# Logits kept inside the last head sum, rows normalised on ScalarE, combining in pieces: one change to a language-model block on Trainium2

## The chip, the core and the metric

The kernel runs on one core of a Trainium2 chip: TensorE (PE; its weight loads are PEld), VectorE (DVE), ScalarE (ACT), GpSimd (POOL) and SyncE (SP), with sixteen DMA engines. Each engine works through its own queue in order and waits on semaphores. The metric is the device time of one execution in microseconds: the median of the runs.

## The reference

One block of a language model on 8 sequences of 2048 tokens, D = 128, in fp32:

```python
h = pe[tokens]                                  # a table of 1250 rows
h = h + mlstm(layernorm(h))                     # 8 heads of 32, chunked recurrence
xf = layernorm(h)
probs = softmax(xf @ Wr.T + br)                 # 8 experts
top2_prob, top2_idx = top_k(probs, 2)
o = gelu(xf @ W1[e] + b1[e]) @ W2[e] + b2[e]    # hidden width 256
h = h + sum over the two chosen experts of top2_prob * o
```

The mLSTM part projects up, convolves over 4 taps, makes q, k, v and two gates, and runs the heads with a decaying state from chunk to chunk; its output is gated and projected down.

## The kernel before

Work is cut into steps of 4 sequences x 128 tokens: 16 chunks x 2 groups of sequences, 32 steps in all. A `Step` has a chunk `c`, a group `g` and a running number `n`. Every engine has its own function with a `slot(st)` for a step, and the calls in it are that engine's order, written out by hand; engines meet only by semaphores. Up to four steps are in work at once: in `slot(st)`, `nx` is the next step, `pv`, `pp` and `ppp` the one, two and three before.

**Mixer.** TensorE begins a slot with `turn_x(nx)` (transposes of the next step's up-projected rows into two PSUM banks), then `project_qk`, `turn_h` and `turn_og` of the step before, `turn_k`, `project_vg(nx)`, two halves of `score`, `turn_gates(nx)`, and `attend` for four sequences, with `turn_xn(pp)` and `route(pp)` (the router's logits) inside the last. The second half of `turn_x` uses the bank in which the router's logits were made, so it waits for `top_steps`, which `keep_logits` raises on VectorE. VectorE's slot: `convolve(nx)`, `gate_output(pv)` (this makes `y_s`, from `turn_h`'s result), `weigh_k`, `bias_gates(nx)`, `find_top(ppp)`, `normalise_rows(pp)`, `choose(ppp)`, `weigh_scores` (eight heads, each needs the weights that ScalarE made), `gate_rows(nx)`, `decay_state`, `sum_heads` for four sequences, `keep_logits(pp)`, `normalise`. ScalarE's slot: `begin_conv`, `exp_weights` in pieces, `keep_q`, `keep_k`, `silu_x`, `keep_v`, `exp_gates`, weights of heads 2 to 5, `log_gates`, `exp_top`, weights of heads 6 and 7, `exp_rows`, `keep_xn`. GpSimd: `scale_rows(pp)` (a power, which gives 1/std), `scatter_rows` (8 indirect DMAs that put normalised rows into the experts' slots in DRAM), gathers of the next rows, and `mask` once the decay rows have landed by DMA. `normalise_rows` waits for the scatter of two steps earlier, as that reads the same buffer `xn`.

**Experts.** Rows are placed in three batches (56, 56 and 40 tiles of 256 rows, 152 in all), each tile of one expert. For tile i, TensorE does `expand(i)`, `turn_tile(i + 1)` and `contract(i - 1)`; VectorE `keep_tile(i + 1)` (`tile_xT`), `pick_w1(i + 2)` and `bias_expert(i - 1)`; ScalarE `bend(i)` (Gelu) and the store of a finished tile. Every fourth tile, TensorE and VectorE load the next four expert numbers into registers with `experts`, which also checks them. The router's work for the last three steps is strewn over the first 23 tiles.

**Combining.** Once all tiles of a batch are stored and `move_slots` has told where rows went, GpSimd's `fetch` gathers the two expert rows of each token of a step (8 indirect DMAs into one of four buffers; it waits for the combine of four steps earlier). `combine` on VectorE adds them to h, weighted: eight instructions, in two rounds. Beside the tiles that is done from tile 68 on (`COMBINE`), every fifth tile, ahead of `keep_tile`, for `BESIDE` = 17 steps; the other 15 come after the tile loop. SyncE loads h for it and stores the outcome (`load_h1`, `store_out`), and loads the tiles' rows.

## Time and profile before

| what | us |
|---|---|
| median of 3 runs | 1853.24 (1850.73 to 1856.35) |
| the profiled execution | 1843.65 |
| its span, first to last instruction | 1841.9 |
| TensorE, VectorE, ScalarE, GpSimd busy | 1483.3, 1349.3, 804.9, 933.8 |
| granted TensorE clock, mean over the span | 0.929 of full speed |

Busy times are sums over the whole span. The stages have different limits, so they are read by stage: a wait that ends a chain in one stage says more than the busy share of an engine. A row of the timeline has its start, its duration, engine, line and operation, and in brackets the idle time of the engine ahead of it with what ended it ("issue": nothing that the profile shows).

### The profile page before, as it was taken

What the parts mean: (1) busy time and instruction counts of PE and PEld (TensorE: products, weight loads), DVE (VectorE), ACT (ScalarE), POOL (GpSimd) and SP (SyncE); (2) the same over time, 40 slices, a digit from 0 to 9 for tenths busy, and PEclk for the clock granted to TensorE, in tenths of its full rate; (3) what the DMA queues carried; (4) which work ended last, traced back from release to release, by engine and by line L of the source; (5) the groups of instructions that cost most, each with busy time, mean ns of one, the idle gap of its engine ahead of it and who ended that gap; (6) DMA issues with size and microseconds to landing.
All of it is one profiled execution on the core that took longest, in us unless ns stands there. A gap on an engine that the chain in (4) does not pass through costs nothing. (4 is left out here: it accounts for less than half of the span.)

```text
span 1841.9 us, 34400 instructions
## 1 busy us (share of the span) xinstructions
PE 1483.3 (81%) x10581; PEld 1217.5 (66%) x10581; DVE 1349.3 (73%) x4380; ACT 804.9 (44%) x2047; POOL 933.8 (51%) x882
## 2 busy tenths in 40 slices
PE   3488989999899997989998999888788988888300
PEld 1277767777677786677776777776677877777200
DVE  4268888888888888888888888898656555555512
ACT  1256455554555544555545555445233333333100
POOL 0232365544566455455546555455431067656776
PEclk8689999999999999999999999999889999999755
DMA  2532322333223333223332233343234466665632
GB/s 78 165 102 88 127 96 101 113 119 127 93 103 114 112 133 115 94 101 112 110 138 95 100 112 110 119 134 94 65 109 131 129 182 200 179 185 174 178 105 80
DMA packets 151296, 222.00 MB, mean 121 GB/s; under 512 B 23847, under 2 KB 128333, under 8 KB 147021
## 3 DMA queue, kind: packets, MB, share of 16 engines
q1 hardware_dynamic: 98317, 123.80, 19.7%
q0 software_dynamic: 30912, 76.07, 14.1%
q10 hardware_dynamic: 21888, 19.93, 3.2%
q8 instruction: 89, 1.46, 0.3%
q14 instruction: 90, 0.74, 0.1%
HBM read 159.24 MB, written 60.48 MB: 119 GB/s over the span
## 5 line engine op out<-in xcount | busy, mean ns | idle before, releaser
L1605 POOL TENSOR_SCALAR_AFFINE_SELECT decay<-decay 128x2048 f32<-128x2048 f32 x64 | 127.0, 2004 | 463.6 <-DMA decay<-stab_dram 463.6
L1649 POOL DMA_INDIRECT expert_rows<-slot_out,out_slots x256 | 246.6, 963 | 186.3 <-DMA slot_out<-tile_out 78.5
L1617 POOL DMA_INDIRECT slot_in<-xn,slot_i x256 | 271.8, 1062 | 131.4 <-issue 73.9
L1473 ACT ACTIVATE decay<-decay,cols 128x128 f32<-128x128 f32 x1024 | 308.4, 387 | 18.1 <-POOL decay L1605 18.0
L735 PE MATMUL bank<-v,decay 128*128 128x132 f32 x2048 | 286.9, 288 | 9.9 <-DVE decay L1014 9.9
L735 PEld LDWEIGHTS bank<-v,decay 128*128 128x128 f32 x2048 | 259.6, 198 | 16.2 <-DVE decay L1014 13.9
L1542 ACT ACTIVATE hidden<-bank,w_now 128x256 f32<-128x256 f32 x304 | 128.6, 471 | 254.6 <-PE bank L863 246.4
L863 PE MATMUL bank<-tile_xT,w_now 128*128 128x256 f32 x608 | 165.6, 396 | 31.6 <-DVE tile_xT L1305 30.9
L1014 DVE TENSOR_TENSOR decay<-bank,decay 128x512 f32<-128x512 f32 x256 | 162.1, 683 | 10.6 <-ACT decay L1473 9.1
L870 PE MATMUL bank<-w_all,hidden 128*128 x1216 | 167.1, 281 | 1.4 <-ACT hidden L1542 1.4
L1588 POOL DMA_INDIRECT x_rows<-table_x,ids_T x132 | 126.0, 955 | 72.2 <-issue 39.9
L870 PEld LDWEIGHTS bank<-w_all,hidden 128*128 128x128 f32 x1216 | 151.3, 195 | 4.0 <-issue 1.8
L1588 POOL DMA_INDIRECT po_rows<-table_po,ids_T x128 | 126.5, 988 | 38.5 <-issue 38.3
L1305 DVE COPY tile_xT<-bank 128x256 f32<-128x256 f32 x152 | 64.4, 424 | 109.2 <-PE bank L854 104.0
L683 PE MATMUL bank<-wvg,xm 128*128 128x272 f32 x512 | 131.7, 412 | 11.9 <-ACT xm L1447 8.4
L708 PE MATMUL bank<-qT,kT 32*128 32x128 f32 x2048 | 130.2, 285 | 13.1 <-DVE decay L1014 11.3
L863 PEld LDWEIGHTS bank<-tile_xT,w_now 128*128 128x128 f32 x608 | 106.7, 196 | 45.5 <-DVE tile_xT L1305 35.5
L708 PEld LDWEIGHTS bank<-qT,kT 32*128 32x128 f32 x2048 | 112.0, 188 | 33.8 <-DVE decay L1014 21.6
L959 DVE SCALAR_TENSOR_TENSOR conv<-bank,taps,conv 128x512 f32<-128x512 f32 x192 | 129.4, 744 | 1.1
L1431 ACT ACTIVATE conv<-bank,taps 128x512 f32<-128x512 f32 x64 | 44.0, 691 | 188.0 <-PE bank L625 188.0
L683 PEld LDWEIGHTS bank<-wvg,xm 128*128 128x128 f32 x512 | 93.2, 194 | 44.4 <-ACT xm L1447 19.4
L641 PE MATMUL bank<-xm,wq 128*128 128x512 f32 x256 | 121.2, 618 | 0.7 <-DVE osum L1053 0.7
(177 smaller groups left out, 2708.9 us busy)
## 6 DMA issues: line engine op xcount, KB each, us to landing
decay<-stab_dram SPq DMA_DIRECT2D x32, 2048.0 KB, 7.0
tile_rows<-slot_in SPq DMA_DIRECT2D x152, 128.0 KB
slot_out<-tile_out ACTq DMA_DIRECT2D x152, 128.0 KB
h<-h_sb SPq DMA_DIRECT2D x32, 256.0 KB, 2.5
h_again<-h SPq DMA_DIRECT2D x32, 256.0 KB, 3.9
out<-out_rows SPq DMA_DIRECT2D x32, 256.0 KB, 2.6
slot_in<-xn,slot_i POOLq DMA_INDIRECT x256, 2.2
expert_rows<-slot_out,out_slots POOLq DMA_INDIRECT x256
```

The source lines that it names most:

```text
L683: last = T.matmul(OX[b % 2][:, 0:INNER + 2 * NH], xm[st.g][:, k, b * L:(b + 1) * L], wvg[:, k, :], start=k == 0, stop=k == KT - 1)
L708: one = T.matmul(SC[r][:, b * L:(b + 1) * L], kT[rows, k, b * L:(b + 1) * L], qT[rows, k, b * L:(b + 1) * L], start=True, stop=True)
L735: last = T.matmul(o[:, k * HPK * E1:(k + 1) * HPK * E1], decay[st.g][:, b * NH + k * HPK + r, 0:L], v1[st.g][:, b, k, r, :, :].rearrange(" ...
L863: T.matmul(bank[1 + t.g + 2 * k][:, 0:TR], w1_now[t.n % AHEAD][:, k * P:(k + 1) * P], tile_xT[t.g][:, :], start=True, stop=True).then_inc( ...
L870: last = T.matmul(bank[6 + t.g][:, r * P:(r + 1) * P], hidden[t.g][:, k, r * P:(r + 1) * P], w2_all[:, bass.ds(e, 1), k * D:(k + 1) * D].r ...
L959: V.scalar_tensor_tensor(at, PJ[k][:, :].rearrange("p (b t) -> p b t", b=G), taps[:, k, TAPS - 1 - by:TAPS - by], at, ALU.mult, ALU.add).t ...
L1014: V.tensor_tensor(e, SC[r][:, :].rearrange("p (b t) -> p b t", b=G), e, ALU.mult).then_inc(sd_ready, 1)
L1473: last = A.activation(e, e, ACT.Exp, bias=cols[st.g][:, 0, b * NH + h:b * NH + h + 1])
L1542: A.activation(hidden[t.g][:, k, :], bank[1 + t.g + 2 * k][:, 0:TR], ACT.Gelu, bias=w1_now[t.n % AHEAD][:, FH + k:FH + k + 1]).then_inc(ge ...
L1588: Q.indirect_dma_start(out=rows[st.g][:, b, :], out_offset=None, in_=table[:, :], in_offset=bass.IndirectOffsetOnAxis(ap=ids_T[:, st.c, at ...
L1617: Q.indirect_dma_start(out=slot_in[:, :], out_offset=bass.IndirectOffsetOnAxis(ap=slot_i[st.g][:, j:j + 1], axis=0), in_=xn[st.g][:, j % G ...
L1649: Q.indirect_dma_start(out=expert_rows[st.n % AHEAD][:, j, :], out_offset=None, in_=slot_out[0:rows, :], in_offset=bass.IndirectOffsetOnAx ...
```

## The change

The logits of step pp are copied inside the sum of the last head, between its first and second instruction, and no longer behind it. `choose` stands ahead of `normalise_rows`. `normalise_rows` on VectorE keeps one small instruction, the bias -mean/std; the four rows are then made on ScalarE (`scale_xn`), with a scale and a bias operand for each, between the weights of heads 2 to 5 and `log_gates`. The wait for the scatter moves to ScalarE with it. `add_residual` gets a wait for the rows of two steps earlier. A combine beside the tiles is cut in four: two instructions in each of four tiles, behind `keep_tile`; 16 steps are combined there instead of 17, and SyncE stores two tiles later. `experts` leaves the check of its registers out.

```diff
@@ -119,7 +119,7 @@
     TILE_SHIFT = TR.bit_length() - 1
     AHEAD = 4
     COMBINE = T0[1] + 12
-    BESIDE = (NT - 1 - COMBINE) // 5 + 1
+    BESIDE = (NT - COMBINE) // 5
     assert FK == 2 and TR == 1 << TILE_SHIFT and SLOT_ROWS < 1 << 24 and PER_CHUNK == 8 and RPT == 2
     assert BT[0] == BT[1] and BT[0] >= 48 and NT % AHEAD == 0 and T0[2] % AHEAD == 0 and BESIDE < NSTEP
 
@@ -172,6 +172,7 @@
         ln_var = sb("ln_var", [P, G])
         minus_half = sb("minus_half", [P, G])
         ln_rstd = sb("ln_rstd", [P, G])
+        ln_bias = sb("ln_bias", [P, G])
         xn = [sb(f"xn{g}", [P, G, D]) for g in range(2)]
         xnT = sb("xnT", [P, GT])
         logits = sb("logits", [P, G, NE])
@@ -391,6 +392,7 @@
         out_stored = sem2("out_stored")
         ln_steps = sem("ln_steps")
         ln_scaled = sem("ln_scaled")
+        ln_biased = sem("ln_biased")
         xn_ready = sem("xn_ready")
         xn_T = sem("xn_T")
         xn_T_kept = sem("xn_T_kept")
@@ -430,7 +432,8 @@
 
         def experts(engine, first, n):
 
-            _, values = nc.values_load_multi_w_load_instructions(schedule_row[0:1, 1, first:first + n], engines=[engine], min_val=0, max_val=NE - 1)
+            _, values = nc.values_load_multi_w_load_instructions(schedule_row[0:1, 1, first:first + n], engines=[engine], min_val=0, max_val=NE - 1,
+                                                                    skip_runtime_bounds_check_because="the expert is a count of at most NE - 1, held there by a minimum")
             return dict(zip(range(first, first + n), values))
 
         def batch_of(st):
@@ -565,7 +568,7 @@
                 n, at = divmod(i - COMBINE + 8, 5)
                 if at == 0 and 0 <= n < BESIDE:
                     load_h1(tile(n))
-                n, at = divmod(i - COMBINE - 6, 5)
+                n, at = divmod(i - COMBINE - 8, 5)
                 if at == 0 and n >= 0:
                     store_out(tile(n))
 
@@ -577,7 +580,7 @@
                         wait_dma(sp, scattered, Step(NC - 1, g), TOP * G)
                 load_tiles(first, beside)
             loaded = min((NT - 1 - COMBINE + 8) // 5 + 1, BESIDE)
-            stored = (NT - 1 - COMBINE - 6) // 5 + 1
+            stored = (NT - 1 - COMBINE - 8) // 5 + 1
             for n in range(stored, NSTEP):
                 while loaded < min(n + AHEAD, NSTEP):
                     load_h1(tile(loaded))
@@ -993,6 +996,7 @@
             def add_residual(st):
                 wait(dve, down_proj, 1, st, 1)
                 wait_dma(dve, h1_stored, st.before)
+                wait(dve, xn_ready, 1, st.before, 1)
                 V.tensor_tensor(h1_sb[st.g][:, :, :], PJ[0][:, :].rearrange("p (b d) -> p b d", b=G), po_rows[st.g][:, :, 0:D], ALU.add).then_inc(h1_summed, 1)
 
             def sigmoid_gates(st):
@@ -1091,10 +1095,8 @@
 
             def normalise_rows(st):
                 wait(dve, ln_scaled, 1, st, 1)
-                wait_dma(dve, scattered, st.before, TOP * G)
-                for b in range(G):
-                    last = V.tensor_scalar(xn[st.g][:, b, :], h1_sb[st.g][:, b, :], ln_mv[:, b, 0:1], ln_rstd[:, b:b + 1], ALU.subtract, ALU.mult)
-                last.then_inc(xn_ready, 1)
+                wait(dve, xn_ready, 1, st.prev, 1)
+                V.scalar_tensor_tensor(ln_bias[:, :], ln_mv[:, :, 0], -1.0, ln_rstd[:, :], ALU.mult, ALU.mult).then_inc(ln_biased, 1)
 
             def keep_logits(st):
                 wait(dve, logits_out, 1, st, 1)
@@ -1228,10 +1230,10 @@
                     find_top(ppp)
                 if not is_last(st):
                     bias_gates(nx, (2, 3))
+                if ppp.exists:
+                    choose(ppp)
                 if pp.exists:
                     normalise_rows(pp)
-                if ppp.exists:
-                    choose(ppp)
                 weigh_scores(st, range(0, 4))
                 if not is_last(st):
                     sigmoid_gates(nx)
@@ -1255,9 +1257,12 @@
                 sum_heads(st, 2)
                 if st.n == 8:
                     place_b1()
-                sum_heads(st, 3, lambda: parts(st))
-                if pp.exists:
-                    keep_logits(pp)
+
+                def between():
+                    if pp.exists:
+                        keep_logits(pp)
+                    parts(st)
+                sum_heads(st, 3, between)
                 normalise(st)
 
             first = Step(0, 0)
@@ -1330,26 +1335,28 @@
                     dve.wait_ge(out_slots_steps, done + 3)
                     V.tensor_tensor(out_slots[:, :, :].rearrange("p s k -> p (s k)")[:, lo:hi], slots_moved[:, 0:n], slots, ALU.add).then_inc(slots_at, 1)
 
-            def combine_first(st):
+            def combine_first(st, batches):
 
                 dve.wait_ge(expert_rows_in[st.n % AHEAD], 16 * TOP * G * (st.n // AHEAD + 1))
                 dve.wait_ge(h1_back[st.n % AHEAD], 16 * (st.n // AHEAD + 1))
                 wait(dve, combined, 1, st.prev, 1)
-                for b in range(G):
+                for b in batches:
                     last = V.scalar_tensor_tensor(mixed[:, b, :], expert_rows[st.n % AHEAD][:, b, :], probs_all[:, bass.ds(st.n, 1), b], h1_again[st.n % AHEAD][:, b, :], ALU.mult, ALU.add)
-                last.then_inc(first_added, 1)
-
-            def combine_second(st):
+                if batches[-1] == G - 1:
+                    last.then_inc(first_added, 1)
+
+            def combine_second(st, batches):
 
                 wait(dve, first_added, 1, st, 1)
                 wait_dma(dve, out_stored, st.before)
-                for b in range(G):
+                for b in batches:
                     last = V.scalar_tensor_tensor(out_rows[st.g][:, b, :], expert_rows[st.n % AHEAD][:, G + b, :], probs_all[:, bass.ds(st.n, 1), G + b], mixed[:, b, :], ALU.mult, ALU.add)
-                last.then_inc(combined, 1)
+                if batches[-1] == G - 1:
+                    last.then_inc(combined, 1)
 
             def combine(st):
-                combine_first(st)
-                combine_second(st)
+                combine_first(st, (0, 1, 2, 3))
+                combine_second(st, (0, 1, 2, 3))
 
             dve.wait_ge(schedule_in, 16 * (NB - 1))
             e = experts(mybir.EngineType.DVE, 0, AHEAD)
@@ -1362,10 +1369,11 @@
                     if i + AHEAD == T0[2]:
                         dve.wait_ge(schedule_in, 16 * NB)
                     e.update(experts(mybir.EngineType.DVE, i + AHEAD, AHEAD))
-                if i >= COMBINE and (i - COMBINE) % 5 == 0:
-                    combine(tile((i - COMBINE) // 5))
                 if i + 1 < NT:
                     keep_tile(tile(i + 1))
+                n, piece = divmod(i - COMBINE, 5)
+                if 0 <= n < BESIDE and piece < 4:
+                    (combine_first, combine_second)[piece // 2](tile(n), ((0, 1), (2, 3))[piece % 2])
                 if i + 2 < NT:
                     pick_w1(tile(i + 2), e[i + 2])
                 if i:
@@ -1481,6 +1489,13 @@
                 A.activation(row_f[:, 2, :], row_m[:, :], ACT.Exp, scale=-1.0).then_inc(row_factors, 1)
                 A.activation(row_f[:, 3, :], row_f[:, 0, :], ACT.Exp, bias=row_stab[:, L - 1:L]).then_inc(row_factors, 1)
 
+            def scale_xn(st):
+                wait(act, ln_biased, 1, st, 1)
+                wait_dma(act, scattered, st.before, TOP * G)
+                for b in range(G):
+                    last = A.activation(xn[st.g][:, b, :], h1_sb[st.g][:, b, :], ACT.Identity, scale=ln_rstd[:, b:b + 1], bias=ln_bias[:, b:b + 1])
+                last.then_inc(xn_ready, 1)
+
             def keep_xn(st, out_of=SC[3]):
                 wait(act, xn_T, 1, st, 1)
                 wait(act, logits_out, 1, st.prev, 1)
@@ -1511,6 +1526,8 @@
                     exp_gates(nx)
                 exp_weights(st, range(EARLY, MID))
                 exp_weights(st, range(MID, LATE))
+                if pp.exists:
+                    scale_xn(pp)
                 if not is_last(st):
                     log_gates(nx)
                 if ppp.exists:
@@ -1550,6 +1567,10 @@
                 bend(tile(i))
                 if i:
                     store_tile(tile(i - 1))
+                if i == 3:
+                    scale_xn(LAST.prev)
+                if i == 11:
+                    scale_xn(LAST)
                 if i == 5:
                     keep_xn(LAST.prev, PJ[1])
                 if i == 13:
```

## Rows read from the trace of the kernel before

**Rows 1.** Waits by total: engine, line, waited for: us, times, longest

```profile
POOL expert_rows L1649 <- DMA slot_out<-tile_out: 78.5, 1, 78.5
POOL expert_rows L1649 <- DVE out_rows L1347: 32.5, 8, 19.0
...
PE bank L625 <- DVE logits L1101: 48.5, 28, 4.5
...
DVE y_s L966 <- PE bank L648: 39.9, 27, 4.4
...
ACT gate_log L1463 <- DVE gate_s L1006: 25.3, 27, 2.4
...
DVE xn L1096 <- DMA slot_in<-xn,slot_i: 5.2, 3, 1.9
```

**Rows 2.** Timeline of GpSimd's gathers: start, duration, line, count, idle time before

```profile
1480.79 1.00 POOL L1649 DMA_INDIRECT expert_rows<-slot_out,out_slots  x1 [78.45 <-DMA slot_out<-tile_out]
...
1623.10 1.10 POOL L1649 DMA_INDIRECT expert_rows<-slot_out,out_slots  x1 [18.97 <-DVE out_rows L1347]
...
1724.06 1.03 POOL L1649 DMA_INDIRECT expert_rows<-slot_out,out_slots  x1 [1.41 <-DVE out_rows L1347]
...
1834.26 0.95 POOL L1649 DMA_INDIRECT expert_rows<-slot_out,out_slots  x1 [0.30 <-issue]
```

**Rows 3.** Timeline of TensorE at the start of one mixer step

```profile
614.46 0.60 PE L625 MATMUL bank<-ident,x_rows 128*128 128x128 f32 x4
616.37 0.63 PE L625 MATMUL bank<-ident,x_rows 128*128 128x128 f32 x4 [1.31 <-DVE logits L1101]
616.83 3.60 PE L641 MATMUL bank<-xm,wq 128*128 128x512 f32 x8
```

**Rows 4.** Timeline of VectorE in the same step

```profile
614.73 0.43 DVE L1053 TENSOR_TENSOR osum<-bank,inter 128x264 f32<-128x264 f32 x1 [0.91 <-PE bank L735]
...
616.03 0.19 DVE L1101 TENSOR_TENSOR logits<-bank,brb 128x32 f32<-128x32 f32 x1
...
624.34 1.41 DVE L966 SCALAR_TENSOR_TENSOR y_s<-xm,skipc,bank 128x512 f32<-128x512 f32 x2 [0.94 <-PE bank L648]
...
631.18 1.11 DVE L1096 TENSOR_SCALAR xn<-h_sb,ln_mv,ln_rstd 128x128 f32<-128x128 f32 x4
...
639.75 0.69 DVE L1014 TENSOR_TENSOR decay<-bank,decay 128x512 f32<-128x512 f32 x1 [0.20 <-ACT decay L1473]
```

**Rows 5.** Timeline of ScalarE in the same step

```profile
631.46 4.77 ACT L1473 ACTIVATE decay<-decay,cols 128x128 f32<-128x128 f32 x16
...
642.31 0.38 ACT L1480 ACTIVATE row_f<-row_stab,m_carry 32x128 f32<-32x128 f32 x1
642.60 0.29 ACT L1481 ACTIVATE row_f<-row_m 32x128 f32<-32x128 f32 x1
```

**Rows 6.** Timeline of VectorE: first, last of three long waits

```profile
746.01 0.75 DVE L966 SCALAR_TENSOR_TENSOR y_s<-xm,skipc,bank 128x512 f32<-128x512 f32 x1 [3.74 <-PE bank L648]
...
1255.34 0.75 DVE L966 SCALAR_TENSOR_TENSOR y_s<-xm,skipc,bank 128x512 f32<-128x512 f32 x1 [3.01 <-PE bank L648]
```

**Rows 7.** Line 433, experts: engine, operation, count: shortest/median/longest ns, first and last start

```profile
L433 DVEq FUSED_REGOPS  x152: 183/186/216, 1331.4 to 1700.6; - x152
...
L433 PEldq FUSED_REGOPS  x152: 146/149/165, 1334.1 to 1710.8; - x152
```

**Rows 8.** Timeline of TensorE, starts of five tiles in the tile loop

```profile
1515.80 1.03 PE L863 MATMUL bank<-tile_xT,w_now 128*128 128x256 f32 x4
...
1519.17 1.13 PE L863 MATMUL bank<-tile_xT,w_now 128*128 128x256 f32 x4 [1.23 <-DVE tile_xT L1305]
...
1521.25 1.03 PE L863 MATMUL bank<-tile_xT,w_now 128*128 128x256 f32 x4
...
1523.23 1.03 PE L863 MATMUL bank<-tile_xT,w_now 128*128 128x256 f32 x4
...
1525.90 0.38 PE L863 MATMUL bank<-tile_xT,w_now 128*128 128x256 f32 x1
```

## The prediction

> **What bounds the kernel now.** I read the waits first, grouped over the whole run, then the timeline of each stage at the place where the long waits sit. The run has three stages: 32 mixer steps, 152 expert tiles, and a tail in which only GpSimd gathers rows and VectorE combines them.
>
> The end first, since it decides what an earlier gain is worth. GpSimd fetches expert rows in 256 indirect DMAs, 8 for each of 32 steps. It can start when tile 55 is stored, and it idles 78.5 us for that [rows 1]: the first fetch is at 1480.79, the last at 1834.26 [rows 2]. Between the last two rows that bracket the tail, 1724.06 and 1834.26, lie 87 gathers without a wait, so 110.20 / 87 = 1.267 us each. All 256 take 255 x 1.267 = 323.0 us from first to last start; the trace has 353.5. The difference, 30.4, is the eight waits put down to out_rows: 32.5 us [rows 1], less the 0.3 us that every gather waits to be issued (8 x 0.3 = 2.4), 30.1. One of them, 18.97 us [rows 2], is not a combine: it stands before the first fetch of the second batch, which also needs tile 111 stored, and the combine that it needs was long done. So from the store of tile 55 on the kernel is a GpSimd stream with 30 us of holes, and 7.6 us behind it (1841.9 less 1834.26). Whatever shortens the tile loop after tile 55 counts only by these holes; whatever brings tile 55 forward counts in full.
>
> The mixer: TensorE begins a step with turn_x, whose second half waits for the logits of two steps back: 48.5 us in 28 waits [rows 1]. In the step shown, the first half starts at 614.46, the second at 616.37, the q projection at 616.83 [rows 3]. VectorE gets there late: sum of the last head at 614.73, after a wait of 0.91 us for TensorE, state, then the logits at 616.03 [rows 4]. From there VectorE runs on to y_s, where it waits for TensorE again (39.9 us in 27 waits [rows 1]; 0.94 here [rows 4]); then come gates, rows, choosing and the eight weighings, the last at 639.75, which is also when ScalarE's last weights come (a wait of 0.20 [rows 4]). VectorE and ScalarE are thus level in the second half of a step, and TensorE and VectorE alternate in the first.
>
> **The change part by part.** *Logits inside the last head sum.* The logits copy moves ahead of osum, into the 0.91 us in which VectorE waits for TensorE [rows 4]. Its input is ready there, since route stands before the last own matmuls in TensorE's queue. So it costs nothing; without that wait it would cost its 0.1 to 0.2 us. TensorE then goes straight on: first half 614.46, second 0.46 later (the second half takes 616.37 to 616.83 [rows 3]), projection at 615.38, where osum (614.73 plus 0.43) is just done. That is 616.83 - 615.38 = 1.45 us earlier. What is late next is VectorE itself: it can start y_s earlier only by what it now waits there, since the convolution ahead of it is tied to osum. So each step gains the smaller of 1.45 and its y_s wait. Of the 39.9 us, the 4.4 of the last step drop out (no turn_x), and three waits, from 3.74 to 3.01 [rows 6], are capped at 1.45: 39.9 - 4.4 - 10.0 = 25.5 in the other 23, of which some ten stand a little above 1.45 and lose about 1.3 to the cap. 24.2 + 3 x 1.45 = **28.6 us** gained over steps 4 to 30.
>
> *Rows on ScalarE.* VectorE loses four instructions of 1.11 us together [rows 4] and gets one on 128x4, 0.17 by the small ones of the step (its wait is for GpSimd's power of the step's start, long done; queued behind it are the weighings). ScalarE gets four activations between its weights of heads 2 to 5 and the logarithm of the gates. Sixteen such with one per-partition operand take 4.77 us, 0.298 each [rows 5]. The new ones have two. The second operand's price is not in the trace; the nearest is the first one's: 0.38 against 0.29 us on the same shape [rows 5], 0.09. So 0.39 each, 1.56 together; the ends are 1.19 (no price) and 1.56 plus another 0.1. ScalarE idles 25.3 / 27 = 0.94 us there for the gates' sigmoid [rows 1], which comes earlier once VectorE is relieved. So its weights of heads 6 and 7, and the last weighing that they gate, come 1.56 - 0.94 = 0.6 us later, and VectorE's 0.9 us of relief ends as a wait there. 27 steps x 0.6 = **16 us lost** (7 to 19). The relief itself buys nothing in these steps. Two steps without a y_s wait lose 0.6 each as well, 1.3.
>
> The Trainium skill (ScalarE: Activation LUTs, Rules for kernel authors) says that multiplying and adding belong on VectorE, not on ScalarE. The rows above side with it for the ordinary step; by it alone this part would be all loss, and the second rival takes that up.
>
> The wait for the scattered rows goes to ScalarE too, about 5 us later in the step, by when they have landed: VectorE's three waits, 5.2 us [rows 1], are gained. *Experts ahead of rows*: choosing no longer stands behind these; in the last step, where TensorE waits for the choice, another 1.1. The residual's new wait is for rows of two steps earlier: nothing.
>
> Mixer: 28.6 - 16 - 1.3 + 5.2 + 1.1 = **17.6 us earlier**.
>
> *Registers unchecked.* Every fourth tile TensorE and VectorE load four expert numbers and check each: a register operation of 0.15 us on TensorE and 0.19 on VectorE, 152 of each [rows 7], with an assert behind each. An ordinary tile takes 1521.25 to 1523.23, 1.98 us, with TensorE filled; the next, with a reload, 1523.23 to 1525.90, 2.67 [rows 8]. The load itself is issued while TensorE still works on queued matmuls, so without checks I expect 1.98: 0.69 a reload. Up to tile 56 there are 15; I count 12, since SyncE's padding and schedule DMAs hold up the tiles behind reloads 28 and 32, and ScalarE's two table loads hold up tile 20: 8.3. VectorE's first reload, ahead of tile 0, gives four checks, 0.9 (an estimate: 4 x 0.19 and the asserts); the rows that no longer stand in front of tile 4, 1.1. **10.3 us**; between 5, if most of the early ones hide behind the router's own chain, and 15. With the mixer the first fetch starts 27.9 us earlier, at 1452.9.
>
> *Combining in four pieces.* A block of eight stops the tile loop: the tile with it takes 1515.80 to 1519.17, 3.37 us, 1.4 more, TensorE waiting 1.23 for tile_xT [rows 8]. A piece of two, about 0.6 us, stands behind the next tile's copy, and VectorE has idle time of that order in each tile (the copy, pick and bias fill 1.1 of 1.98), so five tiles take 9.9 to 10.5 us. A fetch takes 8 x 1.267 = 10.1. Tile 111 is stored 56 tiles after tile 55: 56 x 1.98 = 111 us, while GpSimd reaches its 13th fetch after 12 x 10.1 = 121.6. It no longer waits there as long as a tile takes under 2.17 us; the combine that each fetch needs, four steps back, is earlier still. (The first fetch falls some four tiles after tile 55, so with tile 59; combine n ends with tile 71 + 5n, 26 + 9.9n us later; fetch n + 4 starts 40.4 + 10.1n later.) So all holes close: **30.1 us**. The sixteenth combine instead of the seventeenth in the loop, its load and SyncE's store two tiles later cost nothing: by the same count GpSimd is then some 15 us behind the combine it needs.
>
> The Trainium skill (SBUF — State Buffer, SBUF: two separate sides) says that a VectorE instruction with two SBUF inputs and a GpSimd one can lock each other out. Combines have two such inputs; the gathers beside them in the tail run at 1.267 us, so I take no slowing; by the rule, locked gathers would each run longer and the time would rise by 2.6 us for every 0.01 us (256 gathers).
>
> Sum against the profiled execution (1843.65 us, span 1841.9 and 1.75 around it): 17.6 + 10.3 + 30.1 = 58. 1843.65 - 58 = 1785.7. The median of the runs is 1853.24, 1.0052 of the profiled one: 1785.7 x 1.0052 = **1795 us**.
>
> **Rivals.** *The holes stay.* If pieces and their waits stretch a tile to 2.3 us, tile 111 lands at 56 x 2.3 = 129, 7 us after GpSimd wants it, and the combines fall behind by the loop's end for 14 in all: 1809. For it: VectorE's margin in a tile with a piece is only some 0.2 us. Against: the 10 us of margin at tile 111.
>
> *ScalarE becomes the mixer's bound outright.* If its four rows cost 0.49 each or its scatter wait stalls heads 6 and 7 by 1 us a step, the mixer gains nothing: 1795 + 18 = 1813. For it: the level finish of VectorE and ScalarE. Against: rows land 5 us before ScalarE asks. The rule of the Trainium skill (ScalarE: Activation LUTs, Rules for kernel authors) speaks for it.
>
> *Checks not removed, or hidden.* The register operations remain: 10 us less, 1805.
>
> *More.* ScalarE's rows at 0.3 us and all reloads counted, with TensorE losing fewer stretches of clock to its waits: another 8 + 5 + 5: 1777.
>
> *Slower.* One combine fewer runs beside the tiles. If GpSimd catches up with the combines, twelve fetches instead of eleven follow the loop: 10.1 us more, at the loop's end. It decides only if a tile takes over 2.15 us on average from tile 59 on, and it outweighs the rest only if the mixer and the reloads give nothing either: 1853 + 10 = 1863.
>
> **How the numbers follow.** The forecast, 1785 to 1805, 0.55; holes stay 0.12; ScalarE the bound 0.13; checks 0.04; more 0.10; slower 0.03; no change at all 0.03. The range takes in the bounds of the second operand, the reloads and two rivals: 1772 to 1820. Faster by over 0.3% (about what a measurement here can tell from no change) 0.94, within it 0.03, slower 0.03.
>
> **What would show it.** Right: turn_x has no wait for logits, and a step is about half a microsecond shorter; the weighings of heads 6 and 7 wait for ScalarE about 0.9 us; reload tiles at 1.98; GpSimd gathers without a hole from a first fetch at about 1453 to the end. Wrong: a hole before the 13th fetch, tiles over 2.17 us, a step no shorter than before, scatter waits on ScalarE, or a first fetch later than 1465.

## The result, and the profile after

| | forecast | measured |
|---|---|---|
| median after, us | 1795 (1772 to 1820) | 1781.53 (1780.08 to 1784.50) |
| median before beside it | 1853.24 | 1852.05 |
| ratio | | 0.9624 (95%: 0.9606 to 0.9643) |
| the profiled execution after | 1785.7 | 1784.5, span 1782.5 |

The kernel is faster by 70.5 us in medians, and by 59.15 us from one profiled execution to the other (1843.65 to 1784.5), where the sum had 58. The median lies inside the range, but 3.5 us below the 1785 to 1805 that the forecast gave its largest chance.

The waits of the changed kernel, as in [rows 1] (engine, line, what it waited for: us in total, times, longest):

```profile
POOL expert_rows L1670 <- issue: 77.4, 254, 0.3
POOL expert_rows L1670 <- DMA slot_out<-tile_out: 74.7, 2, 74.4
...
DVE decay L1018 <- ACT decay L1481: 49.8, 65, 1.8
...
PE bank L644 <- DVE osum L1057: 17.9, 8, 3.3
...
DVE y_s L969 <- PE bank L651: 15.8, 10, 4.2
```

The 48.5 us of turn_x for logits are gone, and no gather waits for a combine any more. Two waits are new in size: VectorE now waits 49.8 us for ScalarE's weights, and TensorE's q projection (L644) waits 17.9 us, eight times, for the last head sum.

The gathers, as in [rows 2] (start, duration, line, count, idle time before):

```profile
1453.71 1.00 POOL L1670 DMA_INDIRECT expert_rows<-slot_out,out_slots  x1 [74.41 <-DMA slot_out<-tile_out]
...
1574.75 0.95 POOL L1670 DMA_INDIRECT expert_rows<-slot_out,out_slots  x1 [0.30 <-issue]
...
1774.81 0.95 POOL L1670 DMA_INDIRECT expert_rows<-slot_out,out_slots  x1 [0.30 <-issue]
```

The first fetch was forecast at 1452.9. The middle row is the 13th fetch: the 18.97 us ahead of it have become 0.30. The stream has no hole, and its pace is (1774.81 - 1453.71) / 255 = 1.259 us.

The first tile's expand in the timeline of TensorE, before and after, splits the gain by stage:

```profile
1333.56 0.70 PE L863 MATMUL bank<-tile_xT,w_now 128*128 128x256 f32 x2 [2.63 <-DVE tile_xT L1305]
```

```profile
1318.25 0.48 PE L866 MATMUL bank<-tile_xT,w_now 128*128 128x256 f32 x1 [1.25 <-DVE tile_xT L1310]
```

| stretch, profiled executions | forecast gain | measured gain |
|---|---|---|
| start to first expand | 17.6 + 0.9 = 18.5 | 1333.56 - 1318.25 = 15.3 |
| first expand to first gather | 8.3 + 1.1 = 9.4 | 147.23 - 135.46 = 11.8 |
| first to last gather | 30.1 | 353.47 - 321.10 = 32.4 |

An undisturbed step after the change. ScalarE first (as in [rows 5]), then VectorE's last weighings (as in [rows 4]):

```profile
623.06 4.77 ACT L1481 ACTIVATE decay<-decay,cols 128x128 f32<-128x128 f32 x16
627.73 1.64 ACT L1496 ACTIVATE xn<-h_sb,ln_bias,ln_rstd 128x128 f32<-128x128 f32 x4
629.27 0.24 ACT L1471 ACTIVATE gate_log<-gate_s 128x64 f32<-128x64 f32 x1
629.42 0.21 ACT L1507 ACTIVATE top_e<-below_top 128x32 f32<-128x32 f32 x1
629.53 2.43 ACT L1481 ACTIVATE decay<-decay,cols 128x128 f32<-128x128 f32 x8
...
628.39 1.28 DVE L1018 TENSOR_TENSOR decay<-bank,decay 128x512 f32<-128x512 f32 x2
630.83 0.69 DVE L1018 TENSOR_TENSOR decay<-bank,decay 128x512 f32<-128x512 f32 x1 [1.16 <-ACT decay L1481]
632.00 0.69 DVE L1018 TENSOR_TENSOR decay<-bank,decay 128x512 f32<-128x512 f32 x1 [0.47 <-ACT decay L1481]
```

The rows take 1.64 us, 0.41 each (0.39 forecast). The logarithm comes without a wait, and the weighings of heads 6 and 7 wait 1.16 + 0.47 = 1.63 us for weights queued behind the rows (0.9 forecast). One sign of being wrong showed once: in the last step ScalarE waits 2.2 us for the scatter.

A step with a piece of the placing schedule looks different; TensorE and VectorE from turn_x to y_s:

```profile
682.43 1.04 PE L628 MATMUL bank<-ident,x_rows 128*128 128x128 f32 x8
685.95 5.37 PE L644 MATMUL bank<-xm,wq 128*128 128x512 f32 x8 [2.49 <-DVE osum L1057]
691.16 3.60 PE L644 MATMUL bank<-xm,wk 128*128 128x512 f32 x8
...
681.71 0.18 DVE L1103 TENSOR_TENSOR logits<-bank,brb 128x32 f32<-128x32 f32 x1
681.80 1.27 DVE L1174 TENSOR_TENSOR pad_row<-total,region_f 1x8 int32<-1x8 f32 x1
683.19 1.86 DVE L1177 TENSOR_SCALAR tiles_i<-total_up 128x8 int32<-128x8 int32 x1
685.38 0.42 DVE L1057 TENSOR_TENSOR osum<-bank,inter 128x264 f32<-128x264 f32 x1
...
695.23 1.41 DVE L969 SCALAR_TENSOR_TENSOR y_s<-xm,skipc,bank 128x512 f32<-128x512 f32 x2 [1.90 <-PE bank L651]
```

Here the logits are early, but the schedule's piece still stands ahead of osum, so the wait has only moved from turn_x to the q projection. Its eight matmuls then take 5.37 us instead of 3.65.

### The profile page after: what moved, and what is told of

It reads as the page before. It is cut to its first block and busy times, and to the rows that moved or that the text cites. A ratio compares the mean times of both kernels' runs of the same rounds, so it can differ in the third digit from the quotient of the medians.

```text
span 1782.5 us, 33885 instructions
## 1 busy us (share of the span) xinstructions
PE 1449.3 (81%) x10581; PEld 1208.2 (68%) x10581; DVE 1322.8 (74%) x4284; ACT 849.2 (48%) x2175; POOL 929.7 (52%) x882
## 5 line engine op out<-in xcount | busy, mean ns | idle before, releaser
L1018 DVE TENSOR_TENSOR decay<-bank,decay 128x512 f32<-128x512 f32 x256 | 164.9, 685 | 51.5 <-ACT decay L1481 49.8
L866 PE MATMUL bank<-tile_xT,w_now 128*128 128x256 f32 x608 | 159.7, 385 | 7.7 <-DVE tile_xT L1310 7.1
L873 PE MATMUL bank<-w_all,hidden 128*128 x1216 | 162.7, 277 | 2.2 <-ACT hidden L1559 2.2
L644 PE MATMUL bank<-xm,wq 128*128 128x512 f32 x256 | 127.6, 645 | 17.9 <-DVE osum L1057 17.9
L711 PE MATMUL bank<-qT,kT 32*128 32x128 f32 x2048 | 115.4, 284 | 2.5 <-DVE decay L1018 1.9
L1066 DVE TENSOR_TENSOR state<-bank,state_d 32x66 f32<-32x66 f32 x512 | 112.8, 220 | 5.2
L644 PE MATMUL bank<-xm,wk 128*128 128x512 f32 x256 | 115.1, 592 | 0.0
L711 PEld LDWEIGHTS bank<-qT,kT 32*128 32x128 f32 x2048 | 102.7, 187 | 15.9 <-issue 11.9
```

The lines of the kernel that those rows point to most:

```text
L644: last = T.matmul(SC[at + m][:, :], w[:, k, m * P:(m + 1) * P], xm[st.g][:, k, :], start=k == 0, stop=k == KT - 1)
L711: one = T.matmul(SC[r][:, b * L:(b + 1) * L], kT[rows, k, b * L:(b + 1) * L], qT[rows, k, b * L:(b + 1) * L], start=True, stop=True)
L866: T.matmul(bank[1 + t.g + 2 * k][:, 0:TR], w1_now[t.n % AHEAD][:, k * P:(k + 1) * P], tile_xT[t.g][:, :], start=True, stop=True).then_inc( ...
L873: last = T.matmul(bank[6 + t.g][:, r * P:(r + 1) * P], hidden[t.g][:, k, r * P:(r + 1) * P], w2_all[:, bass.ds(e, 1), k * D:(k + 1) * D].r ...
L1018: V.tensor_tensor(e, SC[r][:, :].rearrange("p (b t) -> p b t", b=G), e, ALU.mult).then_inc(sd_ready, 1)
```

## The experiments

Each part was run alone on the kernel before and taken out of the changed kernel; then ScalarE's rows and the schedule's pieces were moved. "Mixer" is the time from the start of the last weighing of step 2 to that of step 30, "holes" the idle time between gathers beyond 0.3 us each, both read from the timeline of the profiled execution. "Median step" is the median of the 28 steps between, each from last weighing to last weighing. Undisturbed steps have nearly one length, 38.13 or 38.14 us before and 37.32 or 37.33 after the change, but only six of the 28 in the changed kernel reach it. Choosing ahead of the rows was not run by itself; it goes with the rows when these are run alone, and stays when they are taken out.

| kernel | median, us | ratio to before (95%) | mixer | median step | holes |
|---|---|---|---|---|---|
| before (the trace shown) | 1852.05 | 1 | 1090.1 | 38.23 | 30.1 |
| changed | 1781.53 | 0.9624 (0.9606 to 0.9643) | 1080.3 | 37.76 | 0 |
| logits alone | 1822.86 | 0.9856 (0.9814 to 0.9898) | 1072.3 | 37.75 | 31.7 |
| rows alone | 1862.96 | 1.0081 (1.0053 to 1.0110) | 1111.9 | 38.78 | 28.3 |
| unchecked alone | 1817.62 | 0.9826 (0.9784 to 0.9868) | 1098.4 | 38.18 | 14.4 |
| pieces alone | 1827.02 | 0.9890 (0.9850 to 0.9930) | 1093.7 | 38.28 | 8.3 |
| without logits | 1823.25 | 0.9847 (0.9797 to 0.9898) | 1117.7 | 38.78 | 0 |
| without rows | 1777.31 | 0.9605 (0.9557 to 0.9653) | 1067.6 | 37.62 | 0 |
| checked again | 1807.19 | 0.9772 (0.9707 to 0.9836) | 1080.1 | 37.99 | 8.8 |
| without pieces | 1806.84 | 0.9772 (0.9721 to 0.9823) | 1077.5 | 37.95 | 19.5 |
| rows late | 1750.32 | 0.9459 (0.9429 to 0.9489) | 1045.8 | 36.48 | 0 |
| schedule behind the sum | 1772.26 | 0.9577 (0.9547 to 0.9606) | 1066.2 | 37.73 | 0 |
| both moves | 1733.84 | 0.9378 (0.9338 to 0.9418) | 1031.5 | 36.71 | 0 |

The before beside the four "without" and "checked" kernels had a median of 1851.75 us, beside the moves 1848.49, beside the four parts alone 1849.17.

**Logits alone, and taken out.**

```diff
-                sum_heads(st, 3, lambda: parts(st))
-                if pp.exists:
-                    keep_logits(pp)
+                def between():
+                    if pp.exists:
+                        keep_logits(pp)
+                    parts(st)
+                sum_heads(st, 3, between)
```

Alone:

> The kernel before with one part of the change alone: the logits are copied inside the last head sum, ahead of its second instruction. Theory of the prediction: 28.6 us of the mixer, as VectorE's wait ahead of y_s caps the gain in many steps; the rest stays, holes too: 1822 from a median of 1850. Rival: the part is worth the 40 us that undoing it costs the changed kernel: 1810.

Taken out of the changed kernel (the same lines reversed):

> The changed kernel (median 1781.5 us) with one part undone: the logits are again copied behind the last head sum; rows, combining and registers stay as changed. Theory of the prediction: the early copy is worth 28.6 us by itself, whatever else is done, so the time is about 1810, and turn_x waits 1.3 us a step for logits again. Rival: in the changed kernel ScalarE waits for GpSimd's mask at the start of most steps, so the mask's chain sets the step and TensorE's start is hidden; then the loss is confined to the third of the steps without that wait, some 10 us: 1792.

Alone it brings 26.3 us in medians, near the 28.6. Its trace has less: the mixer is 17.8 us shorter than in the trace shown, and 22.4 shorter than the mean of the four traces with the mixer of before (1094.7, worked out below). VectorE's waits for the scatter have grown meanwhile, from 5.2 us in three to 9.9 in six:

```profile
DVE xn L1096 <- DMA slot_in<-xn,slot_i: 9.9, 6, 2.0
```

Taken out it costs 41.7, and the rival that confined the loss to a third of the steps falls: undisturbed steps go from 37.33 to 38.78, the full 1.45 of TensorE's earlier start. The cap by the y_s wait, which the forecast set, does not hold here: without the early logits steps 25 and 26 take 38.78 too, and their y_s waits are 0.16 and 0. Why it does not hold beside ScalarE's rows is not shown by these runs.

**Rows alone, taken out, and late.** Taken out (the wait in `add_residual` and ScalarE's calls of `scale_xn` go as well, not printed here):

```diff
-                wait(dve, xn_ready, 1, st.prev, 1)
-                V.scalar_tensor_tensor(ln_bias[:, :], ln_mv[:, :, 0], -1.0, ln_rstd[:, :], ALU.mult, ALU.mult).then_inc(ln_biased, 1)
+                wait_dma(dve, scattered, st.before, TOP * G)
+                for b in range(G):
+                    last = V.tensor_scalar(xn[st.g][:, b, :], h1_sb[st.g][:, b, :], ln_mv[:, b, 0:1], ln_rstd[:, b:b + 1], ALU.subtract, ALU.mult)
+                last.then_inc(xn_ready, 1)
```

> The kernel before with one part alone: the rows made on ScalarE between the weights of heads 5 and 6, with experts chosen ahead of them. Theory of the prediction: the mixer loses 0.6 us a step, 17.3 in all, and gains 6.3 by waits for the scatter and by the last step, and 1.1 at tile 4: 10 us slower, 1860. Second reading, from the changed kernel with the logits put back (steps of 38.78 us against 38.13, slow steps slower still, mixer 27.6 us longer; 6 us shorter from the last step to tile 59): 22 us slower, 1872. Rival: VectorE's relief counts and the kernel is faster, 1840.

> The changed kernel with one part undone: VectorE makes the four normalised rows again, with the wait for the scatter; choosing stays ahead of them, and logits, combining and registers stay as changed. Theory of the prediction: the rows on ScalarE cost 0.6 us a step net of the relief, 16 + 1.3 us, and give back 6.3 by the scatter waits, so without them the kernel is about 11 us faster: 1770. Second reading, from the trace after: VectorE idles 1.18 us a step for the last weights and would take 0.95 of work back, so 0.2 a step, about 6 us faster less the scatter waits: 1776 to 1782. Rival: VectorE sets the step and the relief is real; four rows back cost 0.95 us in 27 steps: 1807.

Alone the rows make the kernel 13.8 us slower, 0.64 us in each undisturbed step (38.14 to 38.78): the theory's size and sign. Taken out, the mixer is 12.7 us shorter (1080.3 to 1067.6), against 17.3 - 3.3 = 14.0 forecast (of the 5.2 us of scatter waits, 1.85 lies behind step 30); but the median gains only 4.2 us, with intervals that overlap. The rest is given back behind step 30: from there to the first gather the trace has 193.5 us with the rows on ScalarE and 199.4 without, since VectorE makes them at the last step and in tiles 1 to 5.

Then only their place was changed:

```diff
                 exp_weights(st, range(MID, LATE))
-                if pp.exists:
-                    scale_xn(pp)
...
                     exp_rows(nx)
                 if pp.exists:
+                    scale_xn(pp)
                     keep_xn(pp)
```

> The changed kernel, with the four rows on ScalarE moved behind the weights of heads 6 and 7 and the row factors, just ahead of the copy of the turned rows, where ScalarE sits idle 6.0 us in the step read. Theory (ScalarE's rows cost by their place only, as VectorE's last weighings wait behind them): that wait, 1.18 us a step, falls to the 0.2 of before, an ordinary step takes 36.3 us instead of 37.3, and some 25 us go: 1756. Rival: with the rows out of the way another chain sets the step at once, the decay's mask or the turned rows that now come 1.6 us later for TensorE; then it is no better than with the rows on VectorE, 1777, or no better than the changed kernel, 1781.

31.2 us less than the changed kernel. ScalarE's timeline in this kernel:

```profile
613.72 0.26 ACT L1471 ACTIVATE gate_log<-gate_s 128x64 f32<-128x64 f32 x1
613.88 0.21 ACT L1507 ACTIVATE top_e<-below_top 128x32 f32<-128x32 f32 x1
614.00 2.43 ACT L1481 ACTIVATE decay<-decay,cols 128x128 f32<-128x128 f32 x8
618.71 0.40 ACT L1487 ACTIVATE row_f<-row_stab,m_carry 32x128 f32<-32x128 f32 x1 [2.28 <-DVE row_stab L1034]
...
619.80 1.63 ACT L1496 ACTIVATE xn<-h_sb,ln_bias,ln_rstd 128x128 f32<-128x128 f32 x4
625.89 0.60 ACT L1502 ACTIVATE xnT<-bank 128x512 f32<-128x512 f32 x1 [4.46 <-PE bank L776]
```

and VectorE's waits for ScalarE's weights in it:

```profile
DVE decay L1018 <- ACT decay L1481: 12.5, 37, 0.6
```

The same four instructions now stand where ScalarE still waits 4.46 us after them, and VectorE's wait falls from 49.8 to 12.5 us. So does a wait that neither the forecast nor the theory had: in the changed kernel TensorE also waits for the gates' logarithm, which stands behind the rows too. Here that wait is 4.4 us, as in the kernel before. In the changed kernel:

```profile
PE bank L722 <- ACT gate_log L1471: 49.6, 31, 3.4
```

Which of the two waits costs how much is not shown. The median step is 1.28 us shorter (37.76 to 36.48), where the theory had 1.0: it counted the wait ahead of head 6 and left out the 0.47 ahead of head 7 and TensorE's wait. As only their place was changed, the price of the rows was their place. The rule that the prediction cited (the Trainium skill, ScalarE: Activation LUTs, Rules for kernel authors) would put them on VectorE: that kernel takes 1777.3 us, this one 1750.3. Where the page and the runs differ, the runs decide. Of the 27 us between them 21.8 are the mixer's, 0.78 a step, where VectorE is relieved of 1.11 - 0.17 = 0.94; that VectorE's queue sets the step there is argued from this, and no run takes other work off it.

**Registers and pieces.** The registers' edit (checked again is its reverse), then the one that makes the kernel without pieces; pieces alone is the kernel before with its 16 steps of pieces and the later stores.

```diff
-            _, values = nc.values_load_multi_w_load_instructions(schedule_row[0:1, 1, first:first + n], engines=[engine], min_val=0, max_val=NE - 1)
+            _, values = nc.values_load_multi_w_load_instructions(schedule_row[0:1, 1, first:first + n], engines=[engine], min_val=0, max_val=NE - 1,
+                                                                    skip_runtime_bounds_check_because="the expert is a count of at most NE - 1, held there by a minimum")
```

> The kernel before with one part alone: the experts' registers are not checked. Theory of the prediction: 10.3 us by the first fetch, and the holes stay, as only the pieces close them: 1840. Second reading, from the two kernels with one of these parts undone: 15.1 us by the first fetch, and holes of 19.5 instead of 30 us, as tiles after tile 59 are shorter too: 1825.

> The changed kernel with one part undone: the registers of the experts are checked again; logits, rows and combining stay as changed. Theory of the prediction: reload tiles take 2.67 us instead of 1.98, the first fetch comes 10.3 us later, and holes stay closed, as a tile takes 2.15 us on average, under 2.17: 1792. Rival: with a piece on a reload tile VectorE falls behind, a tile takes 2.3 us on average, and holes of 7 to 14 us come back as well: 1799 to 1806.

```diff
+                if i >= COMBINE and (i - COMBINE) % 5 == 0 and (i - COMBINE) // 5 < BESIDE:
+                    combine(tile((i - COMBINE) // 5))
                 if i + 1 < NT:
                     keep_tile(tile(i + 1))
-                n, piece = divmod(i - COMBINE, 5)
-                if 0 <= n < BESIDE and piece < 4:
-                    (combine_first, combine_second)[piece // 2](tile(n), ((0, 1), (2, 3))[piece % 2])
```

> The changed kernel with one part undone: a combine beside the tiles is one block of eight instructions ahead of the next tile's copy again, for the same 16 steps; stores as late as in the changed kernel. Theory of the prediction: the pieces close all holes between GpSimd's gathers, 30.1 us; with blocks they come back: about 1811, with a hole of some 19 us before the 13th fetch. Rival: with unchecked registers a block still costs 1.4 us of tile time, but five tiles take 11.4 us and tile 111 is stored 56 x 1.98 + 9 x 1.5 = 124.4 us after tile 55, where GpSimd comes after 121.6: one hole of 3 us, and the combines stay ahead until the loop ends: about 1785.

> The kernel before with one part alone: combines beside the tiles in four pieces, 16 steps of them. Theory of the prediction: all holes between the gathers close, 30.1 us, and the first fetch stays: 1820. Second reading: with checked registers a tile takes 2.21 us on average and 8.8 us of holes stay: 1829.

Neither theory holds alone. Unchecked registers bring 31.6 us by themselves, three times the 10.3, and pieces 22.2 instead of 30.1: unchecked registers close half of the holes (30.1 to 14.4) and pieces most (to 8.3), together all. The holes that stay, in the kernel checked again and in the one without pieces:

```profile
1594.63 0.95 POOL L1669 DMA_INDIRECT expert_rows<-slot_out,out_slots  x1 [2.97 <-issue]
...
1681.36 1.03 POOL L1669 DMA_INDIRECT expert_rows<-slot_out,out_slots  x1 [5.53 <-DVE out_rows L1352]
```

```profile
1582.65 0.94 POOL L1669 DMA_INDIRECT expert_rows<-slot_out,out_slots  x1 [6.97 <-issue]
...
1676.31 1.03 POOL L1669 DMA_INDIRECT expert_rows<-slot_out,out_slots  x1 [11.99 <-DVE out_rows L1353]
```

The first row of each is the 13th fetch, which needs tile 111. The second is the 21st, which needs the 17th combine, and that stands behind the tile loop: the forecast's slower rival in small. Its point of decision was a tile of 2.15 us on average from tile 59 on. These kernels have 203.5 / 92 = 2.21 (expands at 1471.26 and 1674.74) and 215.0 / 92 = 2.34 (1455.14 and 1670.13), the changed one 186.9 / 92 = 2.03 (1454.37 and 1641.24).

Checking again also costs 15.1 us up to tile 59, where the forecast had 8.3 + 0.9 for the checks. Of it 2.3 lie between step 30 and the first expand; the tiles take 148.9 us instead of 136.1. The largest part of what the sum lacked is in the first reload: tiles 0 and 1 take 3.3 us longer together with checks, where the sum had 0.69 for a reload (3.4 between the kernel before and unchecked alone, 3.16 + 4.59 against 1.91 + 2.42). Reloads at tiles 8 and 16 cost 1.1 each. The table loads at tile 20 hide the check in the kernel before, as forecast (0.03 us between it and unchecked alone), but not here: that tile and the next are 1.2 longer.

**The schedule's pieces.**

```diff
                     if pp.exists:
                         keep_logits(pp)
-                    parts(st)
                 sum_heads(st, 3, between)
+                parts(st)
                 normalise(st)
```

> The changed kernel, with the pieces of the placing schedule (eight steps have one) moved from inside the last head sum to behind it; the logits copy stays inside. Theory (in those steps the sum, held back by the piece, took the logits' place: TensorE's q projection waits for it and then runs at half clock for a while, and VectorE waits 1.8 to 3.1 us ahead of y_s): those y_s waits, 10.9 us in six steps, go: about 1770. Rival: VectorE is the bound in these steps however its work is ordered, the wait goes and its work ends no earlier: 1781.

> The changed kernel with both edits: rows on ScalarE late in its step, and the schedule's pieces behind the last head sum. Theory: the two lie in different steps and at different places, so they add, 25 + 11 us: 1745, with GpSimd's gathers still without a hole. Rival: a shared bound, as the mask's chain, takes the second one: 1756 to 1770.

9.3 us less, near the theory's 10.9, though the two intervals of the ratio touch. In the same step of this kernel TensorE goes from the first half to the projections without a wait, at full speed, and y_s has no wait either:

```profile
683.49 1.04 PE L628 MATMUL bank<-ident,x_rows 128*128 128x128 f32 x8
684.36 3.65 PE L644 MATMUL bank<-xm,wq 128*128 128x512 f32 x8
687.85 3.60 PE L644 MATMUL bank<-xm,wk 128*128 128x512 f32 x8
```

Both moves together: 1733.8 us, 47.7 less than the changed kernel, where the two alone give 31.2 + 9.3 = 40.5. No shared bound shows up; this version beats both kernels.

**Before once more.**

> The kernel before once more, for a second trace of it: its runs lie between 1841.6 and 1859.5 us, those of the changed kernel between 1780.1 and 1784.5. Theory: the spread is in the holes between GpSimd's gathers, where an early or a late combine block moves a fetch, so this trace has another sum of holes than 30 us if its time is another than 1843.65, and the same first fetch, about 1481. Rival: the spread is in the mixer's steps; then the first fetch moves with the time and the holes stay.

1845.47 us, with 29.1 us of holes and the first fetch at 1485.07, 4.3 later, though the execution is only 1.8 longer. The rival fits this one pair better than the theory: the holes hardly move, the mixer does. It took 1096.5 us against 1090.1; steps 16 to 18 alone (ends of the last weighings) 128.8 against 123.4.

## Why the prediction came out as it did

**First fetch and end.** The chain that ends last was read rightly: it is GpSimd's stream from tile 55's store, without holes; the first fetch came 0.8 us from its forecast. That closeness is partly luck, as 3.2 us too much before the first expand met 2.4 too little behind it.

**Conversion: the step that made most of the miss.** "1785.7 x 1.0052 = 1795 us" took one execution's place in the spread for a property of the kernel. The sum itself gave 1785.7 for an execution that took 1784.5, inside the 1780.1 to 1784.5 of the changed kernel's runs. The factor added 9.3 of the 13.5 us. Four traces now show the mixer as it was before (the two of before, unchecked alone, pieces alone: 1090.1, 1096.5, 1098.4, 1093.7; mean 1094.7): the one that the sum was made from is the shortest. Three show it with the rows and logits of the change (changed, checked again, without pieces: 1080.3, 1080.1, 1077.5; mean 1079.3). So the typical gain there is 15.4 us, not the 9.8 between the two profiled executions. That is 5.6 of the 11.4 us by which the medians' gain exceeds the one between these; the other 5.8 stay open.

**Mixer.** Of the forecast 17.6, 1.1 and a scatter wait of 1.85 lie in the last step: 14.7 up to step 30, 15.4 by the means; the last step is 3.1 shorter (35.86 to 32.73), 2.95 forecast. An undisturbed step gains 0.8 us, the median step 0.47 (38.23 to 37.76), about the half microsecond forecast.

The total came out better than its terms, and that is partly luck. By the means, logits alone gain 22.4 and rows alone lose 17.2 (1094.7 to 1111.9), which leaves 5.2; together they gain 15.4, as the early logits are worth 38.4 beside ScalarE's rows (1079.3 to 1117.7). The sum took the parts as independent. One thing that links them is on record: the scatter waits, which grow when the logits alone come early and are gone from these steps with the rows on ScalarE. The rest stays open.

The three capped steps, put at 1.45 each, lie in the six that have a long piece of the schedule (16 to 18, 28 to 30). These gain nothing between the two traces shown (248.0 us before, 251.2 after) and 4.5 by the means, with a spread of 245.5 to 256.3, so their gain is not settled. What the forecast did not see there is that the sum held back by the schedule takes the logits' place; moving the piece brought 9.3 us.

The price of the rows held (14.0 forecast, 12.7 on top of the logits), but it hung on their place ahead of heads 6 and 7, which the forecast took as given, and TensorE's wait for the gates' logarithm behind the rows, 49.6 us in all, was no term of it; further on in ScalarE's queue, ahead of the turned rows, stood 6.0 us of idle time.

**Registers.** The term was too small: 11.5 us up to tile 59 by the part alone (136.5 instead of 147.9 in the tiles, 0.1 ahead of them), 15.1 by taking it out, where the sum had 8.3 + 0.9 for the checks. The first reload, with 3.3 to 3.4 us over two tiles, is the largest part of the difference.

**Holes.** The size was right, the cause was credited to the pieces alone. The 56 x 1.98 in that step already used unchecked tiles; the price of that edit was booked only up to tile 56. By itself each edit leaves holes of 8 to 14 us.

**Rivals.** ScalarE did not take all of the mixer's gain; tiles stayed at 2.03 us on average; reload tiles take 1.98. More had 1777, near the median, but not by its terms: the rows take 0.41 us, not 0.3, and the mean granted clock is 0.924, not above the 0.929 of before. A block or a check put back makes the mechanism of the slower rival visible, but far from its price.

## What to carry to other kernels

When work is moved to an engine with idle time, look where in that engine's queue the idle time lies: the same four instructions made the mixer 34.5 us longer ahead of weights that are waited for than behind them (1080.3 against 1045.8). A copy moved ahead frees its reader only as far as the next thing that the reader needs; find what stands between that and its engine. When a stream with its own pace ends the kernel, price an edit by what it does to the stream's start and to each point where the stream waits, and do not scale a sum by where a single profiled execution lies among the runs.

## What the runs showed of the hardware

TensorE's clock. In the step with the schedule's piece, three windows of the changed kernel (busy us of each engine, then granted clock, DMA share, GB/s): the wait, the stretch behind it, and the time after.

```profile
683.50:686.10 2.60, 0.15 (x1) 0.18 (x2) 2.52 (x6) 1.81 (x6) 2.54 (x2) 1.00 0.00 0
686.20:689.60 3.40, 3.40 (x5) 1.34 (x5) 3.11 (x10) 1.41 (x6) 2.75 (x3) 0.51 0.12 39
689.60:694.60 5.00, 5.00 (x13) 2.08 (x13) 3.72 (x6) 2.66 (x4) 3.78 (x5) 1.00 0.16 52
```

After 2.49 us in which TensorE stood still, the granted clock is 0.51, its lower level of 1.2 GHz, for 3.4 us, and the eight matmuls of the q projection take 5.37 us instead of 3.65. Wait and slow stretch together are 4.2 us in this step. That is no fixed price. In the same step of the kernel before, a wait of 3.10 us is followed by a q projection at the usual pace, with a granted clock of 1.00:

```profile
694.42 0.63 PE L625 MATMUL bank<-ident,x_rows 128*128 128x128 f32 x4 [3.10 <-DVE logits L1101]
694.89 3.60 PE L641 MATMUL bank<-xm,wq 128*128 128x512 f32 x8
```

And in a step of the changed kernel without a piece of the schedule the clock is 0.51 from 942.20 to 945.60, with small matmuls and a wait of 1.52 us for the gates' logarithm ahead of it.

VectorE beside GpSimd's mask. The first instruction of the denominator, den, on 128x32 elements, takes 0.21 us in some steps and up to 2.07 in others. One of the long ones, and the mask beside it:

```profile
1108.99 1.52 DVE L1072 SCALAR_TENSOR_TENSOR den<-osum 128x32 f32<-128x32 f32 x1
...
1106.47 3.97 POOL L1626 TENSOR_SCALAR_AFFINE_SELECT decay<-decay 128x2048 f32<-128x2048 f32 x2 [12.26 <-DMA decay<-stab_dram]
```

It ends at 1110.51, the mask at 1110.44; in 22 of the first 31 steps, all in which den takes over 0.25 us, it ends 0.06 or 0.07 us behind the mask, however early it started. The Trainium skill's rule that the prediction cited, of a VectorE instruction with two SBUF inputs and a GpSimd one (SBUF — State Buffer, SBUF: two separate sides), fits this pair. Nothing of that size shows between combines and gathers: in the changed kernel 137 gathers with a combine beside them follow each other at 1.265 us, the other 118 at 1.253.
